# Another order of four engines' queues, and fewer PSUM banks, in a fused four-layer kernel

## The chip, the cores and the metric

The kernel runs on one core of a Trainium2 chip. Its time is the device time of the core in microseconds; the median of three runs before the change is 68.51 us (68.49 to 68.75). All work is on one set of engines: TensorE (PE) multiplies and writes to PSUM, VectorE (DVE), ScalarE (ACT) and GpSimd (POOL) do the rest, and SyncE (SP) issues the transfers. Each engine works through its own queue in order, and engines wait for each other by semaphores.

## The reference

An image batch x of shape (4, 128, 16, 16) in fp32 goes through four residual layers, each on a group-normalised input:

```python
def _gn(v, G=32, eps=1e-05):              # mean and variance over 4 channels and 256 pixels of one image
    g = v.reshape(B_, G, C_ // G, H_, W_)
    return ((g - mean(g)) / jnp.sqrt(var(g) + eps)).reshape(v.shape)
x = x + _L0_conv_ref(_gn(x), ...)   # attention over 256 tokens of 128 channels, softmax, output projection
x = x + _L1_conv_ref(_gn(x), ...)   # batchnorm, sign, grouped 3x3 conv with binary weights, batchnorm, + input, PReLU
x = x + _L2_conv_ref(_gn(x), ...)   # depthwise 3x3, bn, relu, prune; 1x1 conv, bn, relu, prune
x = x + _L3_conv_ref(_gn(x), ...)   # linear attention, below
return x

# _L3_conv_ref, 8 heads of 16
qkv = jnp.einsum('oc,bcn->bon', w_qkv, xf)
k = jax.nn.softmax(k, axis=-1)
context = jnp.einsum('bhdn,bhen->bhde', k, v)
out = jnp.einsum('bhde,bhdn->bhen', context, q)
out = jnp.einsum('oc,bcn->bon', w_out, out) + b_out[None, :, None]
```

The batchnorm of the second layer takes its mean and variance over all four images, so no image passes it before the last one has arrived.

## The kernel before, in words

Channels lie on the 128 partitions and the 256 pixels of an image on the free axis. Everything stays in on-chip memory between the load of x and the four stores of the result. The four images are the units of work (b = 0 to 3); the depthwise layer works on pairs (p = 0, 1). There is no planner: each engine's block ends with a list of calls such as `norm3(2)`, and that list, written out by hand, is the order of its queue. Every helper first waits for the semaphores of its inputs and of the PSUM bank it overwrites, issues one to a few instructions and increments one semaphore.

The places that the change touches, with their lines:

- **Second layer, batchnorm 1 (VectorE).** `bn1_mean_sq` (L1005) sums into bn_e; `bn1_mean` (L1023) adds epsilon to it (L1025) and, once the fourth root of GpSimd is there, forms the mean (L1028); `bn1_var` (L1032) makes the variance, and GpSimd's `bn_root(0)` (L522, pow at L369) its root. Scale and shift (L1046, L1064) then release ScalarE's `sign_out` (L641), and the convolution (L1467) follows. `norm1(b)` normalises x into res.
- **Second layer, end.** `h1_out(b)` (L1102) for images 2 and 3, `x2_first_out(b)` (L1117) for images 0 and 1, `x1_h1_out` and `x2_out` for images 2 and 3, all on VectorE. ScalarE makes `negative_part(b)` (L664) out of h1 and `square_sum2(b)` (L676) out of x2. TensorE's `depthwise(0, tap)` (L1500) begins when the first two x2 are there; `group_means2` (L1516) stands behind its third tap.
- **Third layer, end.** `less_mean(1)` (L1533) closes the depthwise sums of pair 1; `relu1` (ScalarE) and `prune1_max`, `prune1_weights` (VectorE) make the inputs of `pointwise(1)` (L1553).
- **Fourth layer, statistics.** For each image: `square_sum3` (ScalarE, L683) and `x3_sum_less_floor` (GpSimd, L489); `group_means3` (TensorE, L1545); `group_out` and `group_var` (VectorE, L849, L855); `mean_with_floor` and `gn_root(3, b)` (GpSimd, L496, L466); `norm3` (VectorE, L868; for image 1 it is GpSimd's `norm3_second`).
- **Fourth layer, products.** TensorE's `project_k3`, `project_q3`, `project_v3` (L1572 to L1599) read the normalised t3; `k3_max` (VectorE), `softmax3` (ScalarE) and `rinv3_out` (GpSimd, one over the sum) make the softmax; `transpose_k` (L1601), `context` (L1613), `context_out` (VectorE, L1207), `project_context` (L1627), `project_out` (ScalarE, L725), `output` (L1638), `x4_out` (VectorE, L1215), store (SyncE, L329).
- **`keep_warm(n, bank)`** (L1338) issues n products of ones whose result nothing reads.

PSUM has eight banks. Before, `project_context` writes to bank 4 for images 0 to 2 and to bank 5 for image 3, and `output` to banks 6, 2, 1, 3. Where a bank is used again, the product waits until its last reader is done. TensorE's products in fp32 show as two passes each in the trace.

Of the kernel before, what the change touches and what calls it, by code (L numbers as in the profile page):

```python
# [51 lines left out]
def build(nc, x, early, late, out):  # L52
# [10 lines left out]
    with ctx:  # L63
# [150 lines left out]
        k3_ps = [banks[(6, 2)[b % 2]][:, 0:N] for b in range(B)]  # L214
        vt_ps = banks[5][:, 0:N]
        kt_ps = banks[1][:, 0:N]
        pj_ps = [banks[i][:, 0:C] for i in (4, 4, 4, 5)]
        y_ps = [banks[i][:, 0:N] for i in (6, 2, 1, 3)]
        gn_ps = banks[7]
        cx_ps = [banks[(3, 7)[b % 2]][:, 0:C] for b in range(B)]  # L220

# [111 lines left out]
        def _(pool):  # L333
# [155 lines left out]
            def x3_sum_less_floor(b):  # L489

                pool.wait_ge(x3_ready, b + 1)
                nc.gpsimd.tensor_scalar(mv[:, 3, b, 0:1], floor[:, b:b + 1], -float(N),
                                        x3_sum[:, b:b + 1], ALU.mult,
                                        ALU.add).then_inc(x3_sum_ready, 1)

            def mean_with_floor(b):  # L496

                pool.wait_ge(group_read[3], b + 1)
                nc.gpsimd.tensor_tensor(mean_floor[:, b:b + 1], gs[:, 3, b, 0:1], floor[:, b:b + 1],
                                        ALU.add).then_inc(mean_floor_ready, 1)  # L500
# [9 lines left out]
            def rinv3_out(b):  # L510

                pool.wait_ge(e3_ready, b + 1)
                nc.gpsimd.tensor_tensor(rinv3[:, b:b + 1], sum3[:, b:b + 1], minus_one[:, :],
                                        ALU.pow).then_inc(rinv3_ready, 1)
# [46 lines left out]
            mean_with_floor(1)  # L561
            gn_root(3, 1)
            norm3_second(1)
            rinv3_out(0)
            out_bias_less_floor(2)
            x3_sum_less_floor(2)
            out_bias_less_floor(3)
            x3_sum_less_floor(3)
            mean_with_floor(2)
            gn_root(3, 2)  # L570
            mean_with_floor(3)
            gn_root(3, 3)
            rinv3_out(1)
            rinv3_out(2)
            rinv3_out(3)
        @block.scalar
        def _(act):
# [147 lines left out]
            def project_out(b):  # L725

                act.wait_ge(pj_mm, b + 1)
                act.wait_ge(rinv3_ready, b + 1)
                nc.scalar.activation(proj[:, b, :], pj_ps[b], ACT.Copy,
                                     scale=rinv3[:, b:b + 1]).then_inc(pj_ready, 1)  # L730

            act.wait_ge(setup_done, 1)
# [36 lines left out]
            bn2_diagonal()  # L769
            negative_part(0)  # L770
            negative_part(1)
            square_sum2(0)
            negative_part(2)
            square_sum2(1)
            negative_part(3)
            square_sum2(2)
            square_sum2(3)
            relu1(0, 0)
# [11 lines left out]
            softmax3(1)  # L790
            v3_out(1)
            kt3_out(1)
            q3_out(1)
            softmax3(2)
            v3_out(2)
            softmax3(3)
            project_out(0)
            kt3_out(2)
            v3_out(3)
            kt3_out(3)  # L800
            project_out(1)
            project_out(2)
            project_out(3)
        @block.vector
        def _(dve):
# [12 lines left out]
            def settle(*name):  # L818

                dve.wait_ge(dve_step, made[name])  # L820
# [200 lines left out]
                    op0=ALU.mult, op1=ALU.mult, accum_out=bn1_e2[:, 0:1]), "bn1_e2")  # L1021

            def bn1_mean():  # L1023
                settle("bn1_e2")
                step(nc.vector.tensor_scalar(bn1_e2[:, 1:2], bn1_e2[:, 0:1], EPS, None, ALU.add),  # L1025
                     "bn1_e2_eps")
                dve.wait_ge(rstd_ready[1], B)
                step(nc.vector.scalar_tensor_tensor(  # L1028
                    out=bn1_tmp[:, 1, :], in0=bn1_dev[:, :], scalar=1.0 / B, in1=rstd[:, 1, :],
                    op0=ALU.mult, op1=ALU.mult, accum_out=bn_mv[:, 0, 0:1]), "bn_mv", 0)  # L1030

            def bn1_var():  # L1032
                settle("bn1_e2_eps")
                settle("bn_mv", 0)
                mean = bn_mv[:, 0, 0:1]
                nc.vector.scalar_tensor_tensor(
                    out=bn_ve[:, 0:1], in0=mean, scalar=mean, in1=bn1_e2[:, 1:2], op0=ALU.mult,
                    op1=ALU.subtract, reverse1=True).then_inc(bn_var_ready, 1)
# [221 lines left out]
            group_out(1, 3)  # L1260
            group_var(1, 3)
            bn1_mean_sq()
            bn1_mean()
            bn1_var()
            norm1(2)
            norm1(3)
            bn_scale_out(0)
            bn_shift_out(0)
# [9 lines left out]
            h1_minus_out(0)  # L1278
            h1_minus_out(1)
            bn2_minus_shift()  # L1280
            x2_first_out(0)
            x2_first_out(1)
            h1_out(2)
            h1_out(3)
            x1_h1_out(2)
            x1_h1_out(3)
# [13 lines left out]
            x3_out(1)  # L1300
            group_out(3, 0)
            group_var(3, 0)
            norm3(0)
            prune1_max(1, 1)
            group_out(3, 1)
            prune1_weights(1, 1)
            group_var(3, 1)
            prune1_max(1, 0)
            prune1_weights(1, 0)
            k3_max(0)  # L1310
# [6 lines left out]
            k3_max(1)  # L1317
            group_out(3, 2)
            group_var(3, 2)
            group_out(3, 3)  # L1320
            group_var(3, 3)
            norm3(2)
            context_out(0)
            norm3(3)
            k3_max(2)
            k3_max(3)
            context_out(1)
            q3_out(2)
            x4_out(0)
            context_out(2)  # L1330
            context_out(3)
            q3_out(3)
            x4_out(1)
            x4_out(2)
            x4_out(3)
# [1 line left out]
        def _(pe):  # L1337
# [289 lines left out]
            def project_context(b):  # L1627
                pe.wait_ge(cx_ready, b + 1)
                if b == 0:
                    pe.wait_ge(x3_ready, B)  # L1630
                elif b < 3:
                    pe.wait_ge(pj_ready, b)
                else:
                    pe.wait_ge(vt3_ready, B)
                nc.tensor.matmul(pj_ps[b], ctxT[:, b, :], lp[:, LC["woutT"]],
                                 start=True, stop=True).then_inc(pj_mm, 1)

            def output(b):  # L1638
                pe.wait_ge(q3_done[b], 1)
                pe.wait_ge(pj_ready, b + 1)  # L1640
                if b < 2:
                    pe.wait_ge(e3_ready, b + 3)
                elif b == 2:
                    pe.wait_ge(kt3_ready, B)
                else:
                    pe.wait_ge(cx_ready, 3)
                nc.tensor.matmul(y_ps[b], proj[:, b, :], q3[:, b, :],  # L1647
                                 start=True, stop=True).then_inc(y3_mm, 1)

# [74 lines left out]
            depthwise(1, 8)  # L1724
            less_mean(1)
            group_means3(1)
            keep_warm(3, gap_warm_ps)
            project_v3(0)
            project_k3(0)
            pointwise(1)  # L1730
# [2 lines left out]
            project_k3(1)  # L1733
            project_v3(1)
            project_q3(1)
            group_means3(2)
            context(0)
            group_means3(3)
            transpose_k(1)
            project_k3(2)  # L1740
            project_v3(2)
            project_k3(3)
            context(1)
            project_context(0)
            transpose_k(2)
            project_q3(2)
            project_v3(3)
            transpose_k(3)
            project_context(1)
            output(0)  # L1750
            context(2)
            context(3)
            project_q3(3)
            project_context(2)
            project_context(3)
            output(1)
            output(2)
            output(3)


# [32 lines left out]
```

## Time and profile before

| | before |
|---|---|
| median of three runs | 68.51 us |
| profiled execution, own time | 68.75 us |
| span of its instructions | 67.0 us |
| PE busy | 59.1 us (88%), 662 instructions |
| PE weight load busy | 46.4 us (69%) |
| DVE busy | 43.6 us (65%) |
| ACT busy | 33.2 us (50%) |
| POOL busy | 32.9 us (49%) |
| mean granted TensorE clock | 1.000 |
| share of PE in the chain that ended last | 62% |
| share of DVE / DMA / POOL in it | 13% / 6% / 4% |

The profile is of one execution, the one of 68.75 us; 1.75 us of its time lie outside the span. Shares of busy time are averages over stages that have different limits, and a busy PE need not be a PE at its peak, as ends of matmuls are modelled. The stages in the trace are: first layer to about 24.9 us, batchnorm and convolution to 33.4, end of the second layer to 37.6, depthwise and pointwise to 52.7 (with the fourth layer's first image from 50.2 on), the rest of the fourth layer to 64.8, last stores to 67.0.

### The profile page before, as it was taken

To read this page: it belongs to the slowest core of one execution; us is meant where nothing else is said; L and a number is where in the kernel's file an instruction comes from. 1 tells how busy PE (TensorE), PEld (TensorE's weight loads), DVE (VectorE), ACT (ScalarE), POOL (GpSimd) and SP (SyncE) were. 2 spreads that over 40 slices of the span, in tenths; PEclk is the share of its full clock that TensorE was granted. 3 is DMA by queue.
4 is the path that set the end of the run, shared out by engine and by line. 5 is a ranking of instruction groups with operands and counts; after the bars stand their busy time and mean duration, and the time that the engine had idled before them with its cause. 6 is when DMAs were issued, how large, how long until landed. Compare 5 with 4: busy or idle time off the path is not lost.

```text
span 67.0 us, 1875 instructions
## 1 busy us (share of the span) xinstructions
PE 59.1 (88%) x662; PEld 46.4 (69%) x662; DVE 43.6 (65%) x169; ACT 33.2 (50%) x105; POOL 32.9 (49%) x98
## 2 busy tenths in 40 slices
PE   3998699899999979659998899999999997999930
PEld 2773668789999959458885567666656775999810
DVE  3838868584767598895258980274759697554660
ACT  5201676679788540096047681330645488484300
POOL 5803565888997456793030008018445958460000
PEclk9999999999999999999999999999999999999999
DMA  0698220000000000000000000000000000000224
GB/s 0 172 366 261 47 34 9 0 0 0 0 5 0 15 0 0 0 5 0 10 0 0 0 0 10 0 0 10 0 0 0 10 0 0 5 0 0 78 92 143
DMA packets 2777, 2.13 MB, mean 32 GB/s; under 512 B 976, under 2 KB 2512, under 8 KB 2768
## 3 DMA queue, kind: packets, MB, share of 16 engines
q1 hardware_dynamic: 2768, 2.01, 9.9%
q8 instruction: 5, 0.08, 0.5%
q14 instruction: 4, 0.03, 0.2%
HBM read 1.49 MB, written 0.52 MB: 30 GB/s over the span
## 4 chain that ended last, share of the span: by engine, by line
PE 62%; DVE 13%; issue 9%; DMA 6%; POOL 4%; ACT 2%; SPq 1%
PE bank L1512 12%; PE bank L1467 6%; DMA x<-in_x 6%; PE bank L1425 6%; PE bank L1454 4%; PE bank L1564 3%; PE bank L1401 3%; PE bank L1436 3%; PE bank L1588 3%; PE bank L1647 3%; PE bank L1394 3%; POOL gn_rstd L369 3%; PE bank L1413 2%; PE bank L1578 2%; PE bank L1623 2%
## 5 line engine op out<-in xcount | busy, mean ns | idle before, releaser
L1341 PE MATMUL bank<-warm 128*128 128x256 bf16 x66 | 10.5, 314 | 1.2 <-POOL warm L353 1.2
L369 POOL TENSOR_TENSOR gn_rstd<-gn_var_eps,minus_half 128x1 f32<-128x1 f32 (+2 forms) x12 | 7.4, 617 | 6.0 <-DVE gn_var_eps L859 4.4
L1512 PE MATMUL bank<-x,dw_diag 32*32 32x256 f32 x288 | 9.2, 377 | 0.3 <-DVE x L1123 0.3
L1341 PEld LDWEIGHTS bank<-warm 128*128 128x128 bf16 x66 | 7.3, 117 | 2.7 <-POOL warm L353 1.1
L1512 PEld LDWEIGHTS bank<-x,dw_diag 32*32 32x32 f32 x288 | 5.2, 103 | 2.3 <-issue 0.9
L1467 PE MATMUL bank<-signs,conv_blocks 128*128 128x256 bf16 x36 | 4.3, 276 | 1.2 <-ACT signs L647 1.2
L1467 PEld LDWEIGHTS bank<-signs,conv_blocks 128*128 128x128 bf16 x36 | 3.4, 97 | 2.0 <-issue 1.5
L473 POOL TENSOR_TENSOR mean_diag<-ident_tile,gn_group 128x64 f32<-128x64 f32 x2 | 0.6, 292 | 8.1 <-DVE gn_group L1143 8.1
L1425 PE MATMUL bank<-k,q 128*128 128x256 f32 x16 | 4.2, 386 | 0.2 <-DVE k L952 0.2
L702 ACT ACTIVATE h<-bank,l_shift,dw_scale 128x256 f32<-128x256 f32 x4 | 2.3, 563 | 4.1 <-PE bank L1540 3.6
L1454 PE MATMUL bank<-vt,probT 128*128 128x128 f32 x32 | 4.3, 277 | 0.0
L620 ACT ACTIVATE prob<-bank,nmax 128x256 f32<-128x256 f32 x8 | 3.7, 472 | 0.9 <-DVE nmax L957 0.9
L1454 PEld LDWEIGHTS bank<-vt,probT 128*128 128x128 f32 x32 | 4.0, 192 | 0.0
L1160 DVE TENSOR_SCALAR_CACHE_REDUCE h_linear<-bank,dw_scale 128x256 f32<-128x256 f32 x4 | 1.9, 480 | 3.1 <-PE bank L1540 3.1
L647 ACT ACTIVATE signs<-res,bn_shift,bn_scale 128x256 bf16<-128x256 f32 x4 | 2.1, 592 | 3.6 <-issue 3.6
L686 ACT ACTIVATE squares<-x,floor 128x256 f32<-128x256 f32 x4 | 2.0, 508 | 3.4 <-DVE x L1190 3.2
L957 DVE TENSOR_REDUCE nmax<-bank 128x2 f32<-128x512 f32 x4 | 2.8, 691 | 1.4 <-PE bank L1425 1.3
L403 POOL TENSOR_TENSOR conv_blocks<-conv_sign,conv_mask 128x128 bf16<-128x128 bf16 x9 | 3.3, 398 | 0.1
L369 POOL TENSOR_TENSOR bn_rstd<-bn_var_eps,minus_half 128x1 f32<-128x1 f32 x2 | 1.2, 602 | 4.3 <-DVE bn_var_eps L1080 3.6
L1425 PEld LDWEIGHTS bank<-k,q 128*128 128x128 f32 x16 | 2.9, 196 | 0.6 <-issue 0.4
L1401 PE MATMUL bank<-t,early_params 128*128 128x256 f32 x8 | 2.5, 393 | 0.7 <-DVE t L868 0.7
L1070 DVE BATCH_NORM_STATS2 bn_stats<-bank 128x6 f32<-128x256 f32 x4 | 1.7, 432 | 2.1 <-PE bank L1467 2.1
(197 smaller groups left out, 155.2 us busy)
## 6 DMA issues: line engine op xcount, KB each, us to landing
out<-x SPq DMA_DIRECT2D x4, 128.0 KB, 1.7
late_params<-in_late SPq DMA_DIRECT2D x1, 404.5 KB, 5.0
x<-in_x SPq DMA_DIRECT2D x1, 384.0 KB, 3.9
early_params<-in_early SPq DMA_DIRECT2D x1, 258.0 KB, 4.1
x<-in_x SPq DMA_DIRECT2D x1, 128.0 KB, 2.1
pw_weights<-in_late SPq DMA_DIRECT2D x2, 64.0 KB, 3.5
pw_weights<-in_late SPq DMA_DIRECT2D x4, 32.0 KB, 1.8
l_params<-in_late SPq DMA_DIRECT2D x4, 2.2 KB, 1.7
```

The costliest lines, as they stand in the source:

```text
L369: return nc.gpsimd.tensor_tensor(out_ap, in_ap, minus_half[:, 0:n], ALU.pow)
L403: ins = nc.gpsimd.tensor_tensor(conv_w[:, tap, :].rearrange("p (g o) -> p g o", o=CONV_GROUP), conv_sign[:, tap, :].unsqueeze(1).to_broadc ...
L620: nc.scalar.activation(prob[:, b, par, :], s_ps[b % 2][:, par * N:(par + 1) * N], ACT.Exp, bias=nmax[:, b, par:par + 1], accum_out=psum_ro ...
L647: nc.scalar.activation(signs[:, b, 1:H + 1, 1:W + 1], res[:, b, :].rearrange("p (h w) -> p h w", h=H), ACT.Sign, bias=bn_shift[:, 0:1], sc ...
L702: nc.scalar.activation(h2[:, p, r, :], dw_ps[p][r], ACT.Relu, bias=l2_shift[:, 3 * p + r:3 * p + r + 1], scale=dw_scale[:, p, r:r + 1]).th ...
L957: nc.vector.tensor_reduce(nmax[:, b, :], s_ps[b % 2][:, :].rearrange("p (a c) -> p a c", a=2), X_AXIS, ALU.max, negate=True).then_inc(nmax ...
L1341: nc.tensor.matmul(bank[:, 0:N], warm[:, 0:C], warm[:, :], start=True, stop=True)
L1401: nc.tensor.matmul(k_ps, ep[:, EC["wkT"]], t0[:, b, :], start=True, stop=True).then_inc(k_mm, 1)
L1425: ins = nc.tensor.matmul(s_ps[b % 2][:, par * N:(par + 1) * N], q[:, b, par:N:2], k[:, b, :], start=True, stop=True)
L1454: ins = nc.tensor.matmul(o_ps[b][:, par * C:(par + 1) * C], probT[:, b, j, par, :], vt[:, b, j, :], start=(j == 0), stop=(j == 1))
L1467: ins = nc.tensor.matmul(conv_ps[b], conv_w[:, tap, :], signs[:, b, dy:dy + H, dx:dx + W], start=(tap == 0), stop=(tap == TAPS - 1))
L1512: nc.tensor.matmul(tile_of(p, i, r), dw_diag[of, tap, :], xs[2][of, 2 * p + i, dy:dy + H, dx:dx + W], start=(tap == 0), stop=False)
```

## The change

It rearranges four queues, moves one helper's call from VectorE to ScalarE, adds four warming products and maps PSUM banks anew. No arithmetic is changed.

- Banks: `project_context` uses bank 4 for all four images, `output` banks 6, 2, 6, 2, so `project_context(3)` now waits for `project_out(2)`, and `output(2)`, `output(3)` wait for the first and the second `x4_out`.
- GpSimd: `rinv3_out(0)` and `rinv3_out(1)` are moved.
- ScalarE: `negative_part(2)` and `(3)` are each placed before a `square_sum2`; `project_out(0)`, `(1)` and `kt3_out(2)` come earlier; `q3_out(3)` is now its own.
- VectorE: `norm1(2)` before the mean, epsilon after it; `h1_out(2)` before `x2_first_out`; `norm3(0)` later; `context_out(0)` and `(1)` earlier; `q3_out(3)` gone.
- TensorE: seven `keep_warm` for three; the fourth layer in another order.

```diff
-        pj_ps = [banks[i][:, 0:C] for i in (4, 4, 4, 5)]
-        y_ps = [banks[i][:, 0:N] for i in (6, 2, 1, 3)]
+        pj_ps = banks[4][:, 0:C]
+        y_ps = [banks[(6, 2)[b % 2]][:, 0:N] for b in range(B)]
...
@@ gpsimd
             norm3_second(1)
-            rinv3_out(0)
             out_bias_less_floor(2)
...
             x3_sum_less_floor(3)
+            rinv3_out(0)
             mean_with_floor(2)
             gn_root(3, 2)
             mean_with_floor(3)
+            rinv3_out(1)
             gn_root(3, 3)
-            rinv3_out(1)
             rinv3_out(2)
             rinv3_out(3)
@@ scalar
             negative_part(1)
+            negative_part(2)
             square_sum2(0)
-            negative_part(2)
+            negative_part(3)
             square_sum2(1)
-            negative_part(3)
             square_sum2(2)
...
             kt3_out(1)
+            project_out(0)
             q3_out(1)
             softmax3(2)
             v3_out(2)
+            kt3_out(2)
             softmax3(3)
-            project_out(0)
-            kt3_out(2)
+            project_out(1)
             v3_out(3)
             kt3_out(3)
-            project_out(1)
             project_out(2)
+            q3_out(3)
             project_out(3)
@@ vector
             def bn1_mean():
-                settle("bn1_e2")
-                step(nc.vector.tensor_scalar(bn1_e2[:, 1:2], bn1_e2[:, 0:1], EPS, None, ALU.add),
-                     "bn1_e2_eps")
                 dve.wait_ge(rstd_ready[1], B)
...
+                settle("bn1_e2")
+                step(nc.vector.tensor_scalar(bn1_e2[:, 1:2], bn1_e2[:, 0:1], EPS, None, ALU.add),
+                     "bn1_e2_eps")
 
             def bn1_var():
                 settle("bn1_e2_eps")
-                settle("bn_mv", 0)
...
             bn1_mean_sq()
+            norm1(2)
             bn1_mean()
             bn1_var()
-            norm1(2)
             norm1(3)
...
             bn2_minus_shift()
+            h1_out(2)
             x2_first_out(0)
             x2_first_out(1)
-            h1_out(2)
             h1_out(3)
...
             group_var(3, 0)
-            norm3(0)
             prune1_max(1, 1)
             group_out(3, 1)
+            norm3(0)
+            group_var(3, 1)
             prune1_weights(1, 1)
-            group_var(3, 1)
             prune1_max(1, 0)
...
             group_var(3, 2)
+            context_out(0)
             group_out(3, 3)
             group_var(3, 3)
             norm3(2)
-            context_out(0)
             norm3(3)
             k3_max(2)
+            context_out(1)
             k3_max(3)
-            context_out(1)
             q3_out(2)
             x4_out(0)
             context_out(2)
             context_out(3)
-            q3_out(3)
             x4_out(1)
@@ tensor
             def project_context(b):
...
-                elif b < 3:
+                else:
                     pe.wait_ge(pj_ready, b)
-                else:
-                    pe.wait_ge(vt3_ready, B)
...
             def output(b):
...
                 if b < 2:
                     pe.wait_ge(e3_ready, b + 3)
-                elif b == 2:
-                    pe.wait_ge(kt3_ready, B)
                 else:
-                    pe.wait_ge(cx_ready, 3)
+                    pe.wait_ge(x4_ready, b - 1)
...
             group_means3(1)
-            keep_warm(3, gap_warm_ps)
+            keep_warm(7, gap_warm_ps)
             project_v3(0)
...
             project_q3(1)
+            context(0)
             group_means3(2)
-            context(0)
             group_means3(3)
+            project_context(0)
             transpose_k(1)
             project_k3(2)
             project_v3(2)
             project_k3(3)
             context(1)
-            project_context(0)
+            project_q3(2)
             transpose_k(2)
-            project_q3(2)
+            output(0)
             project_v3(3)
+            project_context(1)
             transpose_k(3)
-            project_context(1)
-            output(0)
             context(2)
+            project_q3(3)
+            output(1)
             context(3)
-            project_q3(3)
             project_context(2)
+            output(2)
             project_context(3)
-            output(1)
-            output(2)
             output(3)
```

## Rows read from the trace of the kernel before

**Rows 1.** The chain of waits, its last stretch: start us, us, what.

```profile
56.32 0.42 DVE t L868
...
57.93 0.43 PE bank L1578 x2
58.36 0.45 PE bank L1623 x4
58.81 0.22 PE bank L1635 x2
59.03 0.22 PE bank L1609 x2
...
59.68 0.45 PE bank L1597 x4
...
64.29 0.48 DVE x L1218
```

**Rows 2.** The page, granted TensorE clock by slices of the span.

```profile
PEclk9999999999999999999999999999999999999999
```

**Rows 3.** Timeline of VectorE, 26 to 28 us: start us, us, what, idle before.

```profile
26.55 0.15 DVE L1025 TENSOR_SCALAR bn_e<-bn_e 128x1 f32<-128x1 f32 x1
26.62 0.15 DVE L1028 SCALAR_TENSOR_TENSOR bn_products<-bn_deviation,gn_rstd 128x4 f32<-128x4 f32 x1
...
26.90 0.22 DVE L1036 SCALAR_TENSOR_TENSOR bn_var_eps<-bn_mean_var,bn_e 128x1 f32<-128x1 f32 x1
27.03 0.73 DVE L868 TENSOR_SCALAR res<-x,gn_group,gn_rstd 128x256 f32<-128x256 f32 x2
```

**Rows 4.** Timeline of VectorE, 36 to 38 us.

```profile
36.55 0.48 DVE L1123 SCALAR_TENSOR_TENSOR x<-h_neg,one_minus_a,bank 128x256 f32<-128x256 f32 x1 [0.24 <-issue]
...
37.40 0.87 DVE L1105 SCALAR_TENSOR_TENSOR h<-bank,bn_scale,res 128x256 f32<-128x256 f32 x2
```

**Rows 5.** Timeline of TensorE's matmuls, from 29 us on.

```profile
29.16 0.50 PE L1467 MATMUL bank<-signs,conv_blocks 128*128 128x256 bf16 x3 [1.21 <-ACT signs L647]
...
37.63 1.53 PE L1512 MATMUL bank<-x,dw_diag 32*32 32x256 f32 x48 [0.31 <-DVE x L1123]
...
49.82 0.49 PE L1341 MATMUL bank<-warm 128*128 128x256 bf16 x3
50.22 0.71 PE L1597 MATMUL bank<-late_params,t 128*128 128x128 f32 x4
...
54.28 0.60 PE L1588 MATMUL bank<-t,late_params 128*128 128x256 f32 x2
54.82 0.38 PE L1550 MATMUL bank<-gn_mean_sq,group_sum 128*128 128x2 f32 x2
...
57.77 0.60 PE L1578 MATMUL bank<-t,late_params 128*128 128x256 f32 x2
...
62.27 0.61 PE L1635 MATMUL bank<-late_params,ctxT 128*128 128x128 f32 x4
62.71 1.55 PE L1647 MATMUL bank<-q,proj 128*128 128x256 f32 x6
```

**Rows 6.** Timeline of VectorE, 49.7 to 50.6 us.

```profile
49.75 0.41 DVE L868 TENSOR_SCALAR t<-x,gn_mean_floor,gn_rstd 128x256 f32<-128x256 f32 x1 [0.67 <-POOL gn_rstd L369]
50.07 0.48 DVE L1160 TENSOR_SCALAR_CACHE_REDUCE h_linear<-bank,dw_scale 128x256 f32<-128x256 f32 x1
```

**Rows 7.** Timeline of ScalarE, 54 to 64 us.

```profile
54.58 0.18 ACT L686 ACTIVATION_READ_ACCUMULATOR squares<-x,floor 128x1 f32 x1
...
62.69 0.62 ACT L729 ACTIVATE proj<-bank,rinv 128x128 f32<-128x128 f32 x2 [1.56 <-PE bank L1635]
```

**Rows 8.** Timeline of GpSimd, 56 to 58 us.

```profile
56.25 0.19 POOL L499 TENSOR_TENSOR gn_mean_floor<-gn_group,floor 128x1 f32<-128x1 f32 x1
56.43 0.70 POOL L369 TENSOR_TENSOR gn_rstd<-gn_var_eps,minus_half 128x1 f32<-128x1 f32 x1
57.11 0.55 POOL L513 TENSOR_TENSOR rinv<-sum,minus_one 128x1 f32<-128x1 f32 x1
```

More of the change, by code:

```diff
@@ L728, in project_out @@
                 act.wait_ge(rinv3_ready, b + 1)
-                nc.scalar.activation(proj[:, b, :], pj_ps[b], ACT.Copy,
+                nc.scalar.activation(proj[:, b, :], pj_ps, ACT.Copy,
                                      scale=rinv3[:, b:b + 1]).then_inc(pj_ready, 1)
@@ L1630, in project_context @@
                     pe.wait_ge(x3_ready, B)
-                elif b < 3:
+                else:
                     pe.wait_ge(pj_ready, b)
-                else:
-                    pe.wait_ge(vt3_ready, B)
-                nc.tensor.matmul(pj_ps[b], ctxT[:, b, :], lp[:, LC["woutT"]],
+                nc.tensor.matmul(pj_ps, ctxT[:, b, :], lp[:, LC["woutT"]],
                                  start=True, stop=True).then_inc(pj_mm, 1)
```

## The prediction, made before the result was known

> **What bounds the kernel now.** I read the chain of waits first. In its last stretch it runs from the third image's normalised t on VectorE (ends 56.74) to the last sum x, and between them stand TensorE groups only, each starting where the one before ends: TensorE's own queue sets the end [rows 1]. Each group's slot, the distance from its start to the next start, is read there: a product of 256 columns (project_k3, project_q3, output) 0.43 us, context 0.45, project_v3 0.45, project_context 0.22, transpose_k 0.22. Next the page's stripes: the granted clock is 9 tenths or more in every slice, the 2.4 GHz level [rows 2]. Then TensorE's timeline, for the places where it waits for data: the convolution after the signs (idle 1.21), depthwise after x2 (0.31), and L1550, group_means3(2), which starts only at 54.82, since its sum of squares ends on ScalarE at 54.76 [rows 5, 7]. So a delay counts fully if it reaches TensorE at one of these data waits, or inserts idle time after 56.8; elsewhere it must first exceed a slack.
>
> **bn1's chain on VectorE** (L1025 to L1036). Before: bn_e at 26.55, the product with rstd at 26.62, the variance at 26.90, and only then norm1(2) and (3), 0.73 for both, hidden under GpSimd's root [rows 3]. After, norm1(2) is ahead of them. It can start beside the last accumulator read, 26.44, and holds the queue for 0.73 - 0.41 = 0.32; the product starts at 26.76, bn_e behind the accumulator read at about 26.85, ends 27.00, and the variance starts 0.04 later, 27.04, since it now has one wait in place of two. That is +0.14, and root, scale, shift and signs follow one another, so the convolution and all behind it move by it. Bounds: 0 if queueing hides it all, 0.32 if the whole slot shows. I take 0.14, built from the rows.
>
> **h1_out(2) ahead of x2_first_out.** Before, VectorE stands idle for 0.24 ahead of x2_first_out(0) at 36.55, so its queue is free at 36.31; two h1_out take 0.87, one slot 0.43 [rows 4]. A queued operation starts some 0.07 before the one ahead ends, so h1_out(2) comes in at 36.24 and frees the queue at 36.67: +0.12, and depthwise(0,0) waits for x2 [rows 5]. Bounds 0 and 0.43. What it wins, an earlier x2 for images 2 and 3, is used only by depthwise(1,0), some 5 us later behind TensorE's unbroken work: nothing. negative_part(2) and (3), now each before a square_sum2, come no earlier than h1 lets them, but group_means2(0) waits behind three depthwise taps (1.5 us from 37.63), which cover them; without this cover they would cost about one activation, 0.5. Early shift so far: 0.14 + 0.12 = **0.26**. From here on I give times on the old scale and add it at the end.
>
> **norm3(0) behind prune1_max(1,1) and group_out(3,1).** prune1_max cannot start before less_mean(1) ends, about 49.78 (0.30 before its row of 50.07); with 0.41 until the accumulator read and about 0.10 for group_out, norm3(0) starts at 50.29 in place of 49.75 [rows 6]: 0.54 later. project_v3(0) follows it, 50.22 to 50.76 [rows 5]. The four added keep_warm (0.11 each from the starts of three in 0.49) would end near 50.6 and so only fill the wait; if norm3 came sooner they would cost up to 0.44. project_v3(0) and project_k3(0) fill 0.97, so pointwise(1) starts at 51.74, its second half at 52.17 where it was 51.99, when the weights came: **+0.18**. The group variance of image 1 and relu1(1,1) come 0.3 to 0.4 earlier, but project_k3(1), behind pointwise(1), had its input already. Bounds 0 and 0.54.
>
> **context(0) ahead of group_means3(2).** project_q3(1) moves from 54.28 to 54.46, context(0) to 54.89, and group_means3(2) to 54.89 + 0.45 = 55.34 in place of 54.82: +0.52, of which 0.18 is the term above and **0.34** new. Before, the wait for the squares and the order were matched; now they are ready (54.94) and the queue is not. group_out, the variance, floor mean, root and norm3(2) follow one another, so t moves from 56.32 to 56.84 and project_k3(2) to 57.31. project_context(0) and transpose_k(1) fit into TensorE's wait for it, if context_out(0) (inserted on VectorE between group_var(3,2) and group_out(3,3)) ends by 56.4; it does by the slots. rinv3_out(0), moved down on GpSimd, ends near 55.9, just before the mean it precedes.
>
> **rinv3_out(1) ahead of gn_root(3,3).** GpSimd: the third root ends at 56.82, the mean of image 3 (0.19) at 56.98, then rinv3_out(1) 0.55 [rows 8], then the root 0.56: 58.04. norm3(3), 0.41, ends 58.48 and project_k3(3) starts at 58.53. Its slot was free at 57.31 + 0.98 = 58.29 (the 0.98 that lies between the two before): **+0.24**. Here a row bears on a rule: the fourth root took 0.70 beside norm3(2) on VectorE, rinv3_out 0.55 alone [rows 8]. The Trainium skill, SBUF — State Buffer, section on the two physically separate sides, has VectorE and GpSimd share one locked port pair. By that rule the new root, with VectorE idle, would be quick, as I have it; with 0.70 the term would be 0.38 and the total 0.14 more.
>
> **The tail.** All four projections now use bank 4 and project_context(3) waits for project_out(2), where it had bank 5 and ran directly behind project_context(2). output(2) is between them. From project_context(2)'s start (62.27) to ScalarE's start 0.42, one activation 0.36 (two overlapping in 0.62), 0.06 to the matmul [rows 5, 7]: a round trip of 0.84, of which the product's own slot is 0.22, so TensorE stands for 0.62. Queued behind it is all that is left, so nothing covers it, and it happens twice, before output(2) and before output(3): **+1.24**. Summing TensorE's slots from project_k3(3) at 58.53 (k3, context, q3, transpose, output, v3, projection, transpose, context, q3, output, context) gives 4.61, so project_context(2) starts at 63.14, output(2) at 63.98, project_context(3) at 64.41, output(3) at 65.25, and the last x 0.63 later, 65.88, against 64.29 [rows 1]. The gain in it: project_context(0) has left this stretch (**-0.22**), and the small stalls of before (5.89 between project_k3(3) at 57.77 and output(3) at 63.66, which is the end of the last six passes, 64.26, less the 0.60 of two; slots of 5.70) go, **-0.19** [rows 1, 5]. The added x4_ready waits of output(2) and (3), for banks 6 and 2, are met a microsecond ahead. q3_out(3) on ScalarE stands between two project_out and is done (0.38) before the second is due. k3_max(3) waits on VectorE behind context_out(1), which needs context(1): 59.6, so its maximum ends near 60.2 and the exponential, behind kt3_out(2), at 61.14; transpose_k(3)'s slot is at 61.17. That is no slack at all. The maximum of image 2, now behind norm3(3), has some 0.4 of slack against transpose_k(2).
>
> **Sum**: 0.14 + 0.12 + 0.18 + 0.34 + 0.24 - 0.22 - 0.19 + 1.24 = 1.85. The last store follows x alone as before, 2.23 after x's end (64.77 to 67.0). The profiled execution took 68.75 for its span of 67.0; it becomes 70.60. It is the slowest of three, 0.24 above their median of 68.51, so against the median: 68.51 + 1.85 = **70.4 us**.
>
> **Rivals.** (a) Only the tail counts: the delays of images 2 and 3 are absorbed, because group_means3(2) or the root is ready sooner than I place it; then 1.85 - 0.34 - 0.24 = 1.27, **69.8**. For it: both terms rest on differences of a few tenths. Against: the chain ran through t of image 2. (b) The exponential of image 3 is later than its slot; transpose_k(3) then holds all behind it. Price some 0.4 (one activation), **70.8**. For it: no slack. Against: nothing is known to be slower. (c) Not slower: TensorE's total work alone sets the end. It decides if output(2) finds its projection ready, that is if ScalarE's round trip is covered; then the 1.24 is gone, project_context(0) fills an old wait, and with the early shift and the absorption of (a) it is 1.27 - 1.24: **68.5**. For it: TensorE's unbroken chain before. Against: in the new queue nothing stands between project and output. (d) The granted clock drops in the new idle times. The rows show 2.4 GHz kept over 1.21 idle [rows 2, 5]; the new waits there are 1.35 and at the end twice 0.62. If the last 1.30 of work ran at half, +1.3: **71.7**. The Trainium skill, TensorE: Matmul & The Clock Gate, Part 1, says that the default is the half clock and that activity releases it; by that rule more idle is a risk, but the trace shows no drop.
>
> **How the numbers follow.** My case 0.62, (a) 0.15, (b) 0.12, (c) 0.07, (d) 0.04. The forecast's own bounds, with the terms' ends taken partly together, are 70.0 to 70.8; the range reaches over (a) and (b), with a little for a mis-sized round trip: **69.4 to 71.1**. A measurement of this kernel tells about 0.5%, 0.34 us, from no change. Slower 0.93; (c) splits into within 0.5% at 0.04 and faster at 0.03.
>
> **What would show it.** In the trace after: the convolution starting near 29.3; depthwise(0,0) near 37.9; project_v3(0) near 51.0, warm matmuls just before it; L1550 for image 2 after context(0), near 55.6; on GpSimd mean, rinv, root in this order and project_k3(3) near 58.8; two TensorE gaps of 0.6 released by ScalarE's proj before the last two outputs; the last x near 66.1. The forecast is wrong if these gaps are absent or under 0.3, or if project_k3(3) starts before 58.3.

## The result, and the profile after

The changed kernel takes 70.46 us (median of four runs, 70.36 to 71.99), the kernel before 68.63 us beside it: ratio 1.0261, 95% interval 1.0224 to 1.0299. The prediction had 70.4, slower, range 69.4 to 71.1. Some executions of every kernel here fall into a slower state (71.99 is one), and ratios and their intervals leave those out. The profiled execution took 70.48 us, with a span of 68.8.

| | before | after |
|---|---|---|
| profiled execution / span | 68.75 / 67.0 us | 70.48 / 68.8 us |
| PE busy | 59.1 us (88%) | 59.6 us (87%) |
| DVE / ACT / POOL busy | 43.6 / 33.2 / 32.9 us | 43.2 / 33.7 / 32.8 us |
| mean granted TensorE clock | 1.000 | 1.000 |

Busy times hardly move: what is longer is waiting. The page's granted clock is unchanged too [rows 2]:

```profile
PEclk9999999999999999999999999999999999999999
```

The chain of waits, the lines that answer to [rows 1] (start us, us, what). Where TensorE's groups followed each other to the last x before, 0.50 us of "issue" (time for which the profile shows no releaser) stands twice between project_context (L1632) and output (L1642):

```profile
56.69 0.42 DVE t L869
...
58.33 0.70 PE bank L1577 x2
...
63.32 0.22 PE bank L1632 x2
63.54 0.50 issue
64.05 0.67 PE bank L1642 x2
64.72 0.22 PE bank L1632 x2
64.94 0.50 issue
65.44 0.68 PE bank L1642 x2
...
66.15 0.48 DVE x L1218
```

What each output waited for is its projection. ScalarE's timeline has the two project_out ending at 63.95 and 65.34, and the outputs start 0.10 behind them:

```profile
63.58 0.37 ACT L729 ACTIVATE proj<-bank,rinv 128x128 f32<-128x128 f32 x1 [1.40 <-PE bank L1632]
...
64.97 0.37 ACT L729 ACTIVATE proj<-bank,rinv 128x128 f32<-128x128 f32 x1 [0.75 <-PE bank L1632]
```

VectorE's timeline at the batchnorm, against [rows 3]: norm1(2) (L869) now stands ahead of the product with rstd (L1026) and of bn_e.

```profile
26.18 0.41 DVE L869 TENSOR_SCALAR res<-x,gn_group,gn_rstd 128x256 f32<-128x256 f32 x1
26.51 0.16 DVE L1026 SCALAR_TENSOR_TENSOR bn_products<-bn_deviation,gn_rstd 128x4 f32<-128x4 f32 x1
...
26.59 0.15 DVE L1030 TENSOR_SCALAR bn_e<-bn_e 128x1 f32<-128x1 f32 x1
26.77 0.22 DVE L1036 SCALAR_TENSOR_TENSOR bn_var_eps<-bn_mean_var,bn_e 128x1 f32<-128x1 f32 x1
```

TensorE's timeline, against [rows 5]. L1549 at 55.27, group_means3(2), now stands behind context(0) (L1622):

```profile
29.04 1.18 PE L1466 MATMUL bank<-signs,conv_blocks 128*128 128x256 bf16 x9 [1.35 <-ACT signs L647]
...
37.53 1.53 PE L1511 MATMUL bank<-x,dw_diag 32*32 32x256 f32 x48 [0.33 <-DVE x L1123]
...
49.72 0.92 PE L1340 MATMUL bank<-warm 128*128 128x256 bf16 x7
50.62 0.71 PE L1596 MATMUL bank<-late_params,t 128*128 128x128 f32 x4
...
54.39 0.60 PE L1587 MATMUL bank<-t,late_params 128*128 128x256 f32 x2
54.83 0.61 PE L1622 MATMUL bank<-kt,vt 128*128 128x128 f32 x4
55.27 0.28 PE L1549 MATMUL bank<-gn_mean_sq,group_sum 128*128 128x2 f32 x2
...
58.33 0.70 PE L1577 MATMUL bank<-t,late_params 128*128 128x256 f32 x2
...
63.16 0.39 PE L1632 MATMUL bank<-late_params,ctxT 128*128 128x128 f32 x2
64.05 0.67 PE L1642 MATMUL bank<-q,proj 128*128 128x256 f32 x2 [0.50 <-issue]
64.55 0.38 PE L1632 MATMUL bank<-late_params,ctxT 128*128 128x128 f32 x2
65.44 0.67 PE L1642 MATMUL bank<-q,proj 128*128 128x256 f32 x2 [0.50 <-issue]
```

**How the runs are compared below.** The second load of x does not land at the same time in each execution. VectorE's first statistics behind it start at 5.10 in the profile before and at 4.83 in the one after; over the experiments it is 4.74 to 5.58. The row after:

```profile
4.83 0.43 DVE L838 BATCH_NORM_STATS2 gn_stats<-x 128x6 f32<-128x256 f32 x1 [0.75 <-DMA x<-in_x]
```

This moves all behind it, and is larger than any single step outside the tail. So beside the medians I give the **stretch** from the first depthwise matmul to the start of the last x4_out: 26.66 us before (37.63 to 64.29), 28.62 after (37.53 to 66.15). Each stretch is read from one execution. How far it can be trusted is seen where no edit touches the fourth layer: the changed kernel, run 9 and run 10 have 28.62, 28.62 and 28.63. Where single steps are compared below, the evidence is the stretch; the medians alone do not tell runs 5 to 8 from the changed kernel.

### The profile page after: what moved, and what is told of

Read it like the earlier page. It is cut to its first block, busy times and chain, and to the rows that moved or that the text cites. A ratio compares the mean times of both kernels' runs of the same rounds, so it can differ in the third digit from the quotient of the medians.

```text
span 68.8 us, 1882 instructions
## 1 busy us (share of the span) xinstructions
PE 59.6 (87%) x666; PEld 47.1 (68%) x666; DVE 43.2 (63%) x168; ACT 33.7 (49%) x106; POOL 32.8 (48%) x98
## 4 chain that ended last, share of the span: by engine, by line
PE 66%; DVE 10%; issue 10%; DMA 5%; POOL 2%; ACT 1%; SPq 1%
PE bank L1511 13%; PE bank L1466 6%; PE bank L1424 5%; DMA x<-in_x 5%; PE bank L1453 4%; PE bank L1577 3%; PE bank L1642 3%; PE bank L1563 3%; PE bank L1400 3%; PE bank L1596 3%; PE bank L1435 3%; PE bank L1587 3%; PE bank L1622 3%; PE bank L1393 3%; PE bank L1412 2%
## 5 line engine op out<-in xcount | busy, mean ns | idle before, releaser
L513 POOL TENSOR_TENSOR rinv<-sum,minus_one 128x1 f32<-128x1 f32 x4 | 2.2, 554 | 2.7 <-ACT e L708 2.7
L1642 PE MATMUL bank<-q,proj 128*128 128x256 f32 x8 | 2.5, 398 | 1.0 <-issue 1.0
```

The source lines that it names most:

```text
L1642: nc.tensor.matmul(y_ps[b], proj[:, b, :], q3[:, b, :], start=True, stop=True).then_inc(y3_mm, 1)
```

## Experiments

All are built from the changed kernel, except the last two, which are built from the kernel before. Ratios are to the kernel before, run beside them; "gained" and "less" are against the changed kernel.

**1. project_context(3) back on bank 5, directly behind project_context(2).**

```diff
-        pj_ps = banks[4][:, 0:C]
+        pj_ps = [banks[i][:, 0:C] for i in (4, 4, 4, 5)]
...
             project_context(2)
-            output(2)
             project_context(3)
+            output(2)
             output(3)
```

> From the changed kernel (70.46 us): project_context(3) back on bank 5 and directly behind project_context(2), nothing else. Theory (the tail is two uncovered round trips TensorE, ScalarE, TensorE): one trip goes. output(2) stays at its place; ScalarE does project_out(2), q3_out(3) and project_out(3) in one run, so output(3) can follow output(2) at once, about 0.88 us earlier: 69.6 us. Rival (ScalarE alone sets the pace of the last outputs, the bank has no part): under 0.3 us gained, 70.2 us or more.

Measured: 69.86 us, ratio to the kernel before 1.0162 (1.0086 to 1.0239); stretch 27.87, so 0.75 less. One round trip is gone. Most of the 0.13 that lack against the expected 0.88 is project_context(3)'s new place, where it waits for context_out(3) (0.16 in the row of L1634). Bank and place were changed together here. In the changed kernel project_context(3) starts 0.50 behind output(2), which is output(2)'s own slot, so there the place holds it and not the bank; what bank 4 alone would cost directly behind project_context(2) was not run. TensorE's timeline:

```profile
63.77 0.39 PE L1634 MATMUL bank<-late_params,ctxT 128*128 128x128 f32 x2
64.32 0.49 PE L1634 MATMUL bank<-late_params,ctxT 128*128 128x128 f32 x2 [0.16 <-DVE ctxT L1212]
64.67 1.32 PE L1644 MATMUL bank<-q,proj 128*128 128x256 f32 x4
```

**2. The whole end of TensorE's queue as before.**

```diff
             context(2)
-            project_q3(3)
-            output(1)
             context(3)
+            project_q3(3)
             project_context(2)
-            output(2)
             project_context(3)
+            output(1)
+            output(2)
             output(3)
```

The diff leaves out that `project_context` is on banks 4,4,4,5 and `output` on 6,2,1,3, with their waits as before.

> From the changed kernel: the whole end of TensorE's queue as before (context 2 and 3, project_q3(3), project_context 2 and 3, output 1, 2, 3), with banks 4,4,4,5 and 6,2,1,3. Theory: both trips are covered, but kt3_out(3) comes later than it did before the change, so context(3) now waits some 0.35 us, and q3_out(3) still stands between the two project_out: 0.9 to 1.0 us gained, 69.5 us. Rival (the tail's price is all of the prediction's 1.24 and comes back in full, with the restarts of the matmul stream on top): 1.3 us gained, 69.1 us.

Measured: 69.90 us, ratio 1.0157 (1.0074 to 1.0241); stretch 27.81, 0.81 less. The rival's 1.3 is excluded. In TensorE's timeline context(3) waits for kt3_out(3), as expected, and it is the second of the two rows:

```profile
61.46 0.61 PE L1622 MATMUL bank<-kt,vt 128*128 128x128 f32 x4
62.30 0.71 PE L1622 MATMUL bank<-kt,vt 128*128 128x128 f32 x4 [0.23 <-ACT kt L722]
```

From project_k3(3) (58.40) to the last x (65.41) it is 7.01 us, 0.49 more than before the change. The two contexts take 1.39 in place of 0.89 (+0.50), project_k3(3)'s slot is 0.54 in place of 0.43 (+0.11), the last three outputs and x 1.68 in place of 1.58 (+0.10), and project_context(0) has left the stretch (-0.22). kt3_out(3) stands later on ScalarE than before the change; ScalarE's order was not undone, so that this would bring the 0.50 back is not shown.

**3. The same order, output on banks 6,2,6,2** (project_context on 4,4,4,5 as in run 2).

> As the run with the whole tail undone, but output keeps banks 6,2,6,2, so output(3) waits for x4_out(1). Theory: output(1) now starts only some 0.9 us before output(3)'s turn, and its x4_out ends 1.1 us after that start, so the wait shows: 0.2 to 0.3 us more than the run with banks 6,2,1,3, 69.8 us. Rival (the bank wait is met as in the changed kernel): no difference, within 0.1 us.

The total can't be used: this profile's granted clock fell in three early slices. One execution that counts took 70.18 us, which is too few for a ratio.

```profile
PEclk9999856999999999999999999999999999999998
```

Behind those slices it is full in all but the last. The stretch is 28.11 against 27.81 in run 2; from project_k3(2) on it is 8.48 us to the last x4_out, against 8.18 in run 2 and 8.99 in the changed kernel. The bank wait shows as expected, 0.30: output(3) starts 0.15 idle behind VectorE's x. In the changed kernel the same wait costs nothing, since the round trips space the outputs out.

```profile
66.97 0.67 PE L1644 MATMUL bank<-q,proj 128*128 128x256 f32 x2 [0.15 <-DVE x L1218]
```

**4. The two waits filled with warming products** (into bank 5, hence the added wait).

```diff
             project_context(2)
+            pe.wait_ge(vt3_ready, B)
+            keep_warm(5, gap_warm_ps)
             output(2)
             project_context(3)
+            keep_warm(5, gap_warm_ps)
             output(3)
```

> From the changed kernel: five warming products (0.54 us) into bank 5 in each of the two waits of the tail, behind project_context(2) and behind project_context(3). Disputed is why an output after a wait takes 0.67 us for its two passes and the next slot 0.50, where in the stream it is 0.60 and 0.43. Theory (its weights are the awaited proj, so their load can't be made ahead, whatever TensorE does meanwhile): unchanged, 70.46 us within 0.1, passes again 0.67. Rival (TensorE restarts slower out of idleness): the fill removes it, 0.07 to 0.1 us at each place, 70.3 us, passes 0.60. If the fill is too long for the wait it would show as up to 0.1 us lost.

Measured: 70.48 us, ratio 1.0241 (1.0185 to 1.0296); stretch 28.62, unchanged to the hundredth. Busy matmuls up to the output do not make it faster:

```profile
63.46 0.71 PE L1340 MATMUL bank<-warm 128*128 128x256 bf16 x5
64.12 0.67 PE L1642 MATMUL bank<-q,proj 128*128 128x256 f32 x2
```

Idleness is thus not the cause of the longer passes. Where the extra time lies is seen in the weight loads of the changed kernel, PEld in its timeline. In the stream a load starts 0.11 ahead of its matmul (L1587: load 54.28, matmul 54.39), behind a wait both start within 0.03 of each other (L1577: 58.33 and 58.33; L1642: 64.02 and 64.05):

```profile
54.28 0.30 PEld L1587 LDWEIGHTS bank<-t,late_params 128*128 128x128 f32 x2
...
58.33 0.30 PEld L1577 LDWEIGHTS bank<-t,late_params 128*128 128x128 f32 x2 [0.22 <-DVE t L869]
...
64.02 0.30 PEld L1642 LDWEIGHTS bank<-q,proj 128*128 128x128 f32 x2 [0.67 <-issue]
```

The Trainium skill, TensorE: Matmul & The Clock Gate, "Step-by-step: what each phase is for", says that TensorE pulls the next weight load ahead of running matmuls. By that rule the load is hidden in a stream, and the trace agrees, with 0.11 us. My theory named too narrow a reason: at L1577 the awaited operand is t, not the weights, and the load comes late all the same, so the wait holds load and matmul together. That the late load makes up the 0.07 to 0.10 is read from these starts; no run moved the load alone.

**5. group_means3(2) ahead of context(0) again**, and **6. also rinv3_out(0) back up on GpSimd.**

```diff
             project_q3(1)
-            context(0)
             group_means3(2)
+            context(0)
```

> From the changed kernel (70.46 us; 28.62 us from the first depthwise matmul to the start of the last x4_out): group_means3(2) is put back ahead of context(0) on TensorE, nothing else. The prediction's step gave this order 0.34 us. Theory (the group's mean is over-determined: rinv3_out(0), moved down on GpSimd, ends at 55.83 just where mean_with_floor(2) starts, and holds it there even when the sums come 0.3 earlier): project_k3(2) comes only 0.1 us earlier, the end 0.1. Rival (the prediction as written): 0.3 us earlier, 70.1 us, 28.3 us in that stretch.

> As the run before, and rinv3_out(0) back up behind norm3_second(1) on GpSimd. Theory (two holders, each enough alone): now the 0.3 us of the order show, project_k3(2) 0.3 earlier than in the changed kernel, 28.3 us in the stretch. Rival (rinv3_out(0) has no part): the same as the run before.

Measured: run 5 70.58 us, ratio 1.0244 (1.0153 to 1.0334), stretch 28.46, 0.16 less. Run 6 median 71.2 us, without a usable ratio (the two executions that count took 70.60 and 70.64); stretch 28.42, 0.20 less. Neither theory holds in size. rinv3_out(0) does hold the mean, as GpSimd's timeline of run 5 shows: it starts 0.41 behind the group's sum, in run 6 0.24. But the root behind it waits for the variance too, and only 0.04 reaches project_k3(2), which starts 19.46 (run 5) and 19.42 (run 6) behind the first depthwise matmul, against 19.63 in the changed kernel.

```profile
55.50 0.56 POOL L513 TENSOR_TENSOR rinv<-sum,minus_one 128x1 f32<-128x1 f32 x1
56.03 0.19 POOL L499 TENSOR_TENSOR gn_mean_floor<-gn_group,floor 128x1 f32<-128x1 f32 x1
56.17 0.55 POOL L369 TENSOR_TENSOR gn_rstd<-gn_var_eps,minus_half 128x1 f32<-128x1 f32 x1
```

**7. gn_root(3,3) ahead of rinv3_out(1).**

```diff
             mean_with_floor(3)
-            rinv3_out(1)
             gn_root(3, 3)
+            rinv3_out(1)
```

> From the changed kernel: gn_root(3,3) ahead of rinv3_out(1) on GpSimd, nothing else. Theory: t of image 3 is ready at 57.3 in place of 57.9, project_k3(3) follows project_v3(2) without a wait: its own wait of 0.19 goes, and the longer first pass behind a wait too (0.1): 0.3 us gained, 28.3 us in the stretch, 70.2 us. Rival (the prediction's size, 0.24, is all): 28.4. Rival (GpSimd's order is not on the path): 28.6.

Measured: 70.27 us, ratio 1.0220 (1.0170 to 1.0270); stretch 28.34, 0.28 less. project_k3(3) follows project_v3(2) in 0.44, and its passes are back at 0.60 from 0.70:

```profile
57.62 0.61 PE L1596 MATMUL bank<-late_params,t 128*128 128x128 f32 x4
58.06 0.60 PE L1577 MATMUL bank<-t,late_params 128*128 128x256 f32 x2
```

One small operation of 0.55 us on an engine that is busy for 48% of the span costs half its length at the end (0.28).

**8. norm3(0) ahead of prune1_max(1,1), three keep_warm.**

```diff
             group_var(3, 0)
+            norm3(0)
             prune1_max(1, 1)
             group_out(3, 1)
-            norm3(0)
-            group_var(3, 1)
             prune1_weights(1, 1)
+            group_var(3, 1)
...
-            keep_warm(7, gap_warm_ps)
+            keep_warm(3, gap_warm_ps)
```

> From the changed kernel: norm3(0) back ahead of prune1_max(1,1), group_var(3,1) behind prune1_weights(1,1), and three keep_warm in place of seven. The prediction's step gave this 0.18. Theory: project_v3(0) starts 0.5 us earlier, pointwise(1) is then bound by its weights, and pointwise, the floors and x3 come 0.2 earlier; the end 0.2: 28.4 us in the stretch, 70.25 us. Rival (the fourth layer's first image is off the path): 28.6.

Measured: 70.36 us, ratio 1.0227 (1.0183 to 1.0271); stretch 28.42, 0.20 less. The theory holds. How much of it is the warming products alone was not tried.

**9. norm1(2) behind bn1_var**, and **10. h1_out(2) behind x2_first_out, with ScalarE's negative_part and square_sum2 as before**. Each was measured in one execution.

```diff
@@ run 9
-            norm1(2)
             bn1_mean()
             bn1_var()
+            norm1(2)
             norm1(3)
@@ run 10, scalar
             negative_part(1)
+            square_sum2(0)
             negative_part(2)
-            square_sum2(0)
+            square_sum2(1)
             negative_part(3)
-            square_sum2(1)
             square_sum2(2)
@@ run 10, vector
-            h1_out(2)
             x2_first_out(0)
             x2_first_out(1)
+            h1_out(2)
             h1_out(3)
```

> From the changed kernel: norm1(2) back behind bn1_var on VectorE; the product ahead of bn_e and the single wait stay. Measured in the trace from the last sum into bn_e (bn_products at 26.09, changed kernel) to the first convolution matmul: 2.81 us before the change, 2.95 after. Theory (norm1's slot is 0.25 of delay, of which the single wait and the new order give 0.11 back): 2.70 us. Rival (norm1's slot costs the net 0.14 alone and the wait nothing): 2.81.

> From the changed kernel: h1_out(2) back behind the two x2_first_out on VectorE, and ScalarE's negative_part and square_sum2 as before. The prediction charged this move 0.12 us; the traces show 0.02 from VectorE's bn_shift (L1055) to the first depthwise matmul: 1.53 us before, 1.55 after. Theory (the second x2_first_out waited for its linear product anyway, so half of the charge is absorbed): 1.53 us here. Rival (the change gained elsewhere and the move costs 0.12): 1.43.

Measured: run 9, from the bn_products of bn1_mean_sq (25.99; 26.35 before, 26.09 after the change) to the convolution (28.68) 2.69 us, one execution of 70.14 us: the theory holds, norm1's slot costs 0.26 and the product's new place with the single wait gives 0.12 of it back. Run 10, from bn_shift (36.24) to the first depthwise matmul (37.77) 1.53 us, one execution of 70.74 us: the theory holds. VectorE's timeline of run 10: the second x2_first_out starts 0.45 behind the first, while in the changed kernel it is 0.40 (36.50 and 36.90). It did not wait for the queue, which would let it start after 0.40.

```profile
36.24 0.21 DVE L1055 SCALAR_TENSOR_TENSOR bn_shift<-bn_mean_var,bn_scale,late_params 128x1 f32<-128x1 f32 x1
36.69 0.48 DVE L1123 SCALAR_TENSOR_TENSOR x<-h_neg,one_minus_a,bank 128x256 f32<-128x256 f32 x1 [0.23 <-issue]
...
37.14 0.48 DVE L1123 SCALAR_TENSOR_TENSOR x<-h_neg,one_minus_a,bank 128x256 f32<-128x256 f32 x1
```

**11 and 12. From the kernel before, only the useful parts.** Run 11:

```diff
@@ scalar
             q3_out(1)
+            project_out(0)
             softmax3(2)
             v3_out(2)
             softmax3(3)
-            project_out(0)
             kt3_out(2)
@@ vector
             group_var(3, 2)
+            context_out(0)
             group_out(3, 3)
             group_var(3, 3)
             norm3(2)
-            context_out(0)
@@ tensor
             group_means3(3)
+            project_context(0)
             transpose_k(1)
...
             context(1)
-            project_context(0)
             transpose_k(2)
```

Run 12 adds the change's version of bn1_mean and bn1_var, with norm1 left behind them.

> From the kernel before (68.63 us; 26.66 us from the first depthwise matmul to the start of the last x4_out): only the useful part of the new order. context_out(0) directly behind group_var(3,2) on VectorE, project_context(0) ahead of transpose_k(1) on TensorE, where it stood idle for 0.35 before project_k3(2), and project_out(0) ahead of softmax3(2) on ScalarE, so that kt3_out(2) comes earlier for transpose_k(3). Theory: a slot of 0.22 leaves TensorE's unbroken end: 26.45 us, 68.4 us. Rival (VectorE's context_out delays the statistics of images 2 and 3 by as much): 26.66, no change.

> As the run before, and in bn1 the product ahead of bn_e with a single wait before the variance, norm1 behind it as in the kernel before. Theory: 0.11 us less from the last sum into bn_e to the first convolution matmul (2.70 in place of 2.81), and 26.45 in the later stretch: 68.3 us. Rival (a second wait costs nothing): 2.81 and 68.4 us.

Measured, beside a kernel before of 68.52 us: run 11 68.30 us (12 runs), ratio to the kernel before 0.9979 (0.9958 to 1.0001); stretch 26.43, 0.23 less than before the change, as expected. Run 12 68.14 us (9 runs), ratio **0.9943** (0.9917 to 0.9969); from bn_products (26.02) to the convolution (28.71) 2.69 us in place of 2.81, stretch 26.42. The interval of run 11 just touches 1, so its gain is shown by the stretch and not by the time; run 12 is faster than both kernels, by 0.6% against the kernel before. In its TensorE timeline project_context(0) (L1634) lies where TensorE had been waiting, and project_k3(2) (L1577) still starts 19.16 behind the first depthwise matmul (37.18), as before the change.

```profile
55.69 0.49 PE L1634 MATMUL bank<-late_params,ctxT 128*128 128x128 f32 x2 [0.24 <-DVE ctxT L1211]
56.02 0.38 PE L1608 MATMUL bank<-ident,e 128*128 128x128 f32 x2
56.34 0.70 PE L1577 MATMUL bank<-t,late_params 128*128 128x256 f32 x2
```

## Why the prediction was right, and which steps were not

The time and the mechanism came out: two uncovered round trips at the end, and small delays ahead of them that reach TensorE. That the sum came out to 0.02 us (1.85 predicted, 1.83 between the medians) is in part luck: two terms were wrong by 0.10 and 0.47 with opposite signs, the path grew by 2.12, and what lies outside it took 0.29 back. Step by step, in us added:

| step | predicted | measured | by |
|---|---|---|---|
| bn1, norm1(2) first | +0.14 | +0.14 | bn_products to convolution 2.81, then 2.95; run 9 |
| h1_out(2) first | +0.12 | +0.02 | bn_shift to depthwise 1.53, then 1.55; run 10 |
| norm3(0) later | +0.18 | +0.20 | run 8 |
| context(0) first | +0.34 | +0.27 | project_k3(2) 0.47 later, less 0.20; runs 5, 6 give 0.16, 0.20 |
| rinv3_out(1) first | +0.24 | +0.19 | project_k3(2) to (3) 0.98, then 1.17; run 7 gives 0.28 |
| the tail, net | +0.83 | +1.30 | project_k3(3) to last x4_out 6.52, then 7.82 |
| sum | +1.85 | +2.12 | |

- **h1_out(2)** was charged in full against depthwise(0,0), and mis-sized: half of the 0.87 for two is 0.43, but they overlap, and its slot is 0.39 (36.11 to 36.50), so the first x2_first_out came 0.07 later and not 0.12. Depthwise waits for the second one, and before the change that one stood 0.44 behind the first, where the queue would allow 0.40, because its own linear product (L1484) was not there: the passes end at 36.88, it starts at 36.99. The step took the first wait of VectorE for the one that ends last. Before:

```profile
35.75 1.13 PE L1484 MATMUL bank<-conv_neg,bn_scale_diag 128*128 128x256 f32 x4 [0.27 <-ACT bn_scale_diag L661]
...
36.99 0.48 DVE L1123 SCALAR_TENSOR_TENSOR x<-h_neg,one_minus_a,bank 128x256 f32<-128x256 f32 x1
```

After:

```profile
36.50 0.47 DVE L1123 SCALAR_TENSOR_TENSOR x<-h_neg,one_minus_a,bank 128x256 f32<-128x256 f32 x1
...
36.90 0.47 DVE L1123 SCALAR_TENSOR_TENSOR x<-h_neg,one_minus_a,bank 128x256 f32<-128x256 f32 x1
```

- **context(0)**: the start of group_means3(2) moved as predicted, by 0.35 beyond the 0.20. But the product had waited for its operand before and did not after: its reader started 0.42 behind it before (54.82 to 55.24) and 0.32 after (55.27 to 55.59), with the weight load 0.11 ahead of the matmul.
- **rinv3_out(1)**: the order came out, and the size nearly (0.19 for 0.24). The fourth root took 0.55 in the changed kernel (57.28), with VectorE idle, as forecast. But in run 7 it took 0.55 as well (56.69), beside norm3(2) on VectorE (56.61 to 57.03), so a norm3 beside it is not enough for the 0.70 of [rows 8]; what is stays open.
- **The tail** has the error of context(0) with the other sign, and larger. There are two uncovered round trips, in the place and for the reason predicted: run 1 takes one away and gains 0.75. But a product behind a wait is dearer than one in the stream (run 4): the trip is 0.89 in place of 0.84 (63.16 to 64.05, 64.55 to 65.44), output(2)'s slot 0.50 in place of 0.43, the last x comes 0.71 behind its output in place of 0.63, and project_k3(3)'s slot is 0.54 in place of 0.43. With a wait of 0.09 ahead of transpose_k(3), for the exponential of image 3, which is rival (b) in small, that is 0.10 + 0.07 + 0.08 + 0.11 + 0.09 = 0.45 of the missing 0.47. The term that was mis-sized is this one, at +0.83 for a measured +1.30: slots were read from the unbroken stream [rows 1] and used where the stream is broken. A row behind a wait was there to read, with 0.70 for the passes of project_k3(2) and 0.53 to the next product at 57.32:

```profile
56.79 0.70 PE L1578 MATMUL bank<-t,late_params 128*128 128x256 f32 x2 [0.35 <-DVE t L868]
```

- **The sum.** 2.12 is what the path lost between bn_products and the last x. The profiled executions differ by 1.73 only: in the one after, the load of x landed 0.27 earlier, and what follows the start of the last x4_out took 4.33 in place of 4.46. The medians differ by 1.83; how much of the remaining 0.29 is the load in those runs is not settled, as they have no traces.
- **Rivals.** (a) is out: undoing its terms gained 0.16 to 0.20 (runs 5 and 6) and 0.28 (run 7), so they were not absorbed. (c) is out: the outputs did wait. (b) came only as the 0.09 above, not as 0.4. (d) is out for the profiled execution: its granted clock was 1.000 with 1.35 us idle before the convolution and 0.50 twice in the tail.

## What to carry to other kernels

Where one engine's unbroken queue sets the end, ask of every move whether its input is ready at the new turn. A product moved into an old wait is free (run 11), and one put directly ahead of its own reader costs the round trip (run 1). Sharing one buffer between neighbours may enforce just that; here it was not tried apart from the order. Price a slot behind a wait by a row behind a wait, as it lacks the overlap that the stream had. When several causes hold one operation, undoing one shows less than its price, as context(3) in run 2. Measure the stretch in the trace as well as the time: most steps here are smaller than what the load of x moves.

## What the runs showed of the hardware

- A TensorE product of 256 columns in fp32, two passes in the trace, takes 0.60 us in the stream and 0.67 to 0.70 behind a wait, and the next product starts 0.50 to 0.54 behind it in place of 0.43; its weight load leads by 0.11 in the stream and by 0 to 0.03 behind a wait. Warming products issued into the wait change nothing (run 4).
- With the same head of the program, the load of x let its first reader start anywhere from 4.74 to 5.58 us over the profiled executions, a spread of 0.84 us, over 1% of this kernel's time.
- On VectorE one wait in place of two, with the operation that the variance needs last placed last, saved 0.12 us of a chain of small operations (runs 9 and 12); the two parts were not separated.
